# Graph attention and a mixture of experts on one core: context rows used as loaded, an order of steps for each engine, five places for weights

**Trace summary.** How to read it: one execution, slowest core, us unless ns; L and a number is a source line. 1 busy time by engine, 2 the same in 40 slices (tenths; PEclk the granted TensorE clock), 3 DMA queues, 4 the chain that set the end, 5 groups by cost and what they waited for, 6 DMA issues and landing times.

```text
span 543.5 us, 6487 instructions
## 1 busy us (share of the span) xinstructions
PE 447.3 (82%) x2363; PEld 343.4 (63%) x2363; DVE 290.3 (53%) x718; ACT 158.9 (29%) x274; POOL 126.5 (23%) x118
## 2 busy tenths in 40 slices
PE   0251697989959888997999999999998999999920
PEld 0220363444445566875789898888887888888810
DVE  5852738888965999768042253332443444343300
ACT  0231521433187201110122242333324233233320
POOL 0477200200000100000230343433133243332211
PEclk9996569899978999998985999999999999999985
DMA  8686160110126500000077977899979798977351
GB/s 256 159 193 187 25 232 0 78 77 2 77 103 232 172 10 11 0 2 0 26 136 253 263 214 243 246 287 283 300 211 322 239 290 248 313 242 229 36 89 12
DMA packets 41058, 85.56 MB, mean 157 GB/s; under 512 B 14496, under 2 KB 14496, under 8 KB 39488
## 3 DMA queue, kind: packets, MB, share of 16 engines
q1 hardware_dynamic: 32208, 67.74, 37.1%
q0 software_dynamic: 6720, 16.07, 15.2%
q10 hardware_dynamic: 2096, 1.31, 0.8%
HBM read 67.01 MB, written 18.10 MB: 157 GB/s over the span
## 4 chain that ended last, share of the span: by engine, by line
PE 65%; DVE 13%; DMA 8%; issue 5%; ACT 4%; another core or an unknown queue 3%; POOL 1%; ACTq 0%; DVEq 0%; POOLq 0%
PE bank L1268 19%; PE bank L1158 10%; PE bank L1160 10%; PE bank L1159 10%; PE bank L1216 8%; PE bank L1153 4%; DMA room<-rows_dram,tok 3%; PE bank L1199 2%; DMA out_dram<-ctx_buf,tok 2%; DMA out_dram<-room 1%; DVE ix L831 1%; PE bank L1185 1%; DMA xs<-in_x_dram 1%; DVE mx L829 1%
## 5 line engine op out<-in xcount | busy, mean ns | idle before, releaser
L1268 PE MATMUL bank<-e1r,ring 128*128 128x80 f32 x1024 | 126.1, 284 | 1.1 <-issue 1.1
L1268 PEld LDWEIGHTS bank<-e1r,ring 128*128 128x128 f32 x1024 | 124.9, 202 | 1.3 <-issue 1.2
L654 POOL DMA_INDIRECT out_dram<-ctx_buf,tok x32 | 49.8, 1556 | 155.2 <-DMA out_dram<-ctx_buf,tok 83.8
L1076 DVE SCALAR_TENSOR_TENSOR sg<-th,bank 128x160 f32<-128x160 f32 (+1 forms) x48 | 21.3, 443 | 119.6 <-ACT th L785 100.4
L785 ACT ACTIVATE th<-bank 128x160 f32<-128x160 f32 (+1 forms) x48 | 19.3, 402 | 163.2 <-PE bank L1160 82.2
L1084 DVE TENSOR_TENSOR down<-ring,down 128x1024 fp32r<-128x1024 f32 x32 | 39.2, 1223 | 46.0 <-ACT down L762 44.2
L1216 PE MATMUL bank<-w,h1T 128*128 128x512 f32 x128 | 59.1, 621 | 1.1 <-DVE sg L900 0.7
L624 POOL DMA_INDIRECT room<-rows_dram,tok x32 | 31.1, 972 | 94.2 <-ACT tok L672 84.8
L1216 PEld LDWEIGHTS bank<-w,h1T 128*128 128x128 f32 x128 | 25.1, 199 | 33.6 <-issue 30.9
L762 ACT ACTIVATE down<-ring 128x1024 fp32r<-128x1024 f32 x32 | 33.8, 1057 | 32.6 <-PE bank L1160 31.4
L1153 PE MATMUL bank<-ident,ring 128*128 128x128 f32 x48 | 8.5, 336 | 25.6 <-DMA ring<-n_L_ffn_shared_gate_dram 13.3
(11 more groups left out here) (171 smaller groups left out, 742.0 us busy)
## 6 DMA issues: line engine op xcount, KB each, us to landing
ring<-in_L_ffn_W_gate_dram SPq DMA_DIRECT2D x32, 512.0 KB
ring<-in_L_ffn_W_up_dram SPq DMA_DIRECT2D x32, 512.0 KB
ring<-in_L_ffn_W_down_dram SPq DMA_DIRECT2D x32, 512.0 KB
xs<-in_x_dram SPq DMA_DIRECT2D x4, 1024.0 KB, 6.3
out_dram<-xs SPq DMA_DIRECT2D x4, 1024.0 KB, 3.9
out_dram<-room POOLq DMA_DIRECT2D x4, 1024.0 KB, 8.0
rows_dram<-ctx_buf SPq DMA_DIRECT2D x2, 1024.0 KB, 5.3
rows_dram<-h1T SPq DMA_DIRECT2D x2, 1024.0 KB, 4.9
```

The lines of the kernel that those rows point to most:

```text
L654: pool.indirect_dma_start(out=out_rows, out_offset=bass.IndirectOffsetOnAxis(ap=tok[:, n:n + 1], axis=0), in_=ey[:, n % 3, :], in_offset=N ...
L1076: link(v.scalar_tensor_tensor(sg[:, i % 2, 0:cols], h, 1.0, bank[2 + i % 2][:, 0:cols], ALU.add, ALU.mult))
L1268: last = pe.matmul(bank[2 + i % 2][:, at:at + CAP], w[:, c, P * k:P * k + P], xgT[:, e % 3, c, :], start=(c == 0), stop=(c == KC - 1))
```

**Starting point.**

| what | value |
|---|---|
| median of three runs | 549.11 us |
| profiled execution, own time | 545.26 us |
| its span in the profile | 543.5 us |
| TensorE (PE) busy, share | 447.3 us, 82% |
| VectorE (DVE) busy | 290.3 us, 53% |
| ScalarE (ACT) busy | 158.9 us, 29% |
| GpSimd (POOL) busy | 126.5 us, 23% |
| moved by DMA | 85.56 MB, mean 157 GB/s |
| mean granted clock of TensorE | 0.921 |

**Computes.**

```python
def gat_layer(x, adj, W, a_self, a_neigh, b):
    feat = einsum('nf,hfo->hno', x, W)
    e = leaky_relu((feat*a_self).sum(-1)[:, :, None] + (feat*a_neigh).sum(-1)[:, None, :], 0.2)
    alpha = softmax(e - 1e10 * (1 - adj)[None], axis=-1)
    out = einsum('hnm,hmo->hno', alpha, feat) + b[:, None, :]
    return elu(transpose(out, (1, 0, 2)).reshape(N, 512))

# adj = layernorm(x): real numbers, 512 x 512 for each graph
z = gat_layer(gat_layer(ctx, adj, W0, ...), adj, W1, ...)    # ctx: 4 x 512 x 128
x = x + z
h = layernorm(x).reshape(2048, 512)
scores = sigmoid(h @ router_w.T)       # 32 experts; 3 of 8 groups, then the best 4 experts
# each expert takes its first 80 tokens
for e in range(32):
    Y[e] = (silu(h[tok[e]] @ W_gate[e]) * (h[tok[e]] @ W_up[e])) @ W_down[e]
out = x + scatter_add(Y * weight) + (silu(h @ shared_gate.T) * (h @ shared_up.T)) @ shared_down.T
```

**Modification.** The first layer now works on context rows as loaded (no gather). The second layer's result z (before the choice of rows, as elu + 1) is stored to DRAM, and GpSimd gathers its rows with an indirect DMA that adds them onto x in SBUF; the missing -1 is taken from the shared output. Each engine has its own written order of steps. The hidden unit of the shared part and of the experts uses Silu in place of Tanh and one VectorE operation fewer; the elu of the first layer uses one operation in place of two, with the columns' sums of W1 taken from the second bias. The check of the gap uses sums of squares of ScalarE in place of statistics of VectorE. Experts' weights have five places (two of them in areas that come free later), the rows are gathered six experts ahead, the rest of the shared units is spread over the first 26 experts, and the shared output has one buffer in place of two.

```diff
-RING = 3
+RING = 5
 XRING = 7
-AHEAD = 5
+AHEAD = 6
...
-        att_order = ["W0", "T0", "A0", "W1", "T1", "V0", "A1", "S0", "B0", "T2", "A2", "B1", "T3", "A3", "B2", "B3", "W2", "R0"]
...
+        before_choice = steps(
+            "C0 A0 A1 A2 C1 A3 O0 Z0 Z1 A4 A5 A6 W0 A7 Z2 C2 Z3 A8 A9 C3 Z4 N0 W1 W2 Z5 W3 F0 Z6 Z7 "
+            "A10 A11")
+        after_choice = steps(
+            "A12 R0 W10 A13 Z8 W11 W12 Z9 Z10 W13 W20 A14 A15 W21 W22 Z11 W23 Z12 X0 X1 Z13 Z14 Z15 "
+            "X2 X3 X4 G0 X5 S0 L0 X6 X7 S1 X8 G1 S2 L1 X9 X10 S3 X11 X12 S4 X13 X14 D0 X15 G2 G3 L2 "
+            "D1 L3 D2 D3 S5 S6 K0 S7 S8 D4 D5 M0 D6 D7 S9 T0 S10 S11")
+        shared_rest = steps("D8 D9 D10 D11 S12 S13 S14 S15 D12 D13 D14 D15")
...
-            while shared_rest and spent + weight[shared_rest[0][0]] <= total * (e + 1) / EXPERTS:
+            while shared_rest and spent + weight[shared_rest[0][0]] <= total * (e + 1) / (EXPERTS - 6):
...
+            def store_z(n):
+                g, t = n // TPG, n % TPG
+                sp.wait_ge(e_ready, n + 1)
+                sp.dma_start(z_dram[g].rearrange("(p t) d -> p t d", p=P)[:, t, :],
+                             zb(n)).then_inc(z_stored[n % ZRING], 16)
...
-            def gather_ctx(g):
-                pool.wait_ge(idx2_ready[g], 16 * TPG)
-                if g >= 2:
-                    pool.wait_ge(tp_full, G_STEP[f"T{g - 2}"] + 1)
-                for t in range(TPG):
-                    pool.indirect_dma_start(
-                        out=ctxg[:, g % 2, t, :], out_offset=None, in_=ctx_rows,
-                        in_offset=bass.IndirectOffsetOnAxis(ap=ix2[:, TPG * g + t:TPG * g + t + 1], axis=0)
-                    ).then_inc(ctxg_ready[g], 16)
+            def gather_z(g):
+                for n in range(TPG * g, TPG * g + TPG):
+                    pool.wait_ge(z_stored[n % ZRING], 16 * (n // ZRING + 1))
...
+                for t in range(TPG * g, TPG * g + TPG):
+                    pool.indirect_dma_start(
+                        out=xs[:, t, :], out_offset=None, in_=z_dram[g],
+                        in_offset=bass.IndirectOffsetOnAxis(ap=ix2[:, t:t + 1], axis=0),
+                        compute_op=ALU.add).then_inc(x1_ready[g], 16)
...
-            for u in adds:
-                kind, n = u
-                if kind == "Y" and n + AHEAD < EXPERTS:
-                    gather(n + AHEAD)
...
+            asked = AHEAD
+            for i in range(2, len(adds)):
+                n = next((n for kind, n in adds[i:] if kind == "Y"), EXPERTS)
+                if asked < min(n + AHEAD + 1, EXPERTS):
+                    gather(asked)
+                    asked += 1
+                add(adds[i])
...
-                    link(v.tensor_scalar(e1[:, n % 2, :], he[:, n % 2, :], 1.0, -1.0, ALU.min, ALU.add))
-                    v.tensor_tensor(h1T[:, g % 2, c, :], e1[:, n % 2, :], hr[:, n % 2, :], ALU.add).then_inc(h1_ready, 1)
...
+                v.scalar_tensor_tensor(h1T[:, g % 2, c, :], he[:, n % 2, :], 1.0, hr[:, n % 2, :], ALU.min,
+                                       ALU.max).then_inc(h1_ready, 1)
...
-                link(v.scalar_tensor_tensor(e1[:, n % 2, :], th[:, n % 2, :], 1.0, sg[:, n % 2, :], ALU.min, ALU.max))
-                v.scalar_tensor_tensor(xs[:, n, :], e1[:, n % 2, :], -1.0, xs[:, n, :], ALU.add,
-                                       ALU.add).then_inc(x1_ready, 1)
+                v.scalar_tensor_tensor(zb(n), zb(n), 1.0, sg[:, n % 2, :], ALU.min, ALU.max).then_inc(e_ready, 1)
...
-                link(v.scalar_tensor_tensor(sg[:, i % 2, 0:cols], h, 1.0, bank[2 + i % 2][:, 0:cols], ALU.add, ALU.mult))
-                v.scalar_tensor_tensor(h, sg[:, i % 2, 0:cols], 0.5, up, ALU.mult, ALU.mult).then_inc(gu_free, 1)
+                v.tensor_tensor(h, h, up, ALU.mult).then_inc(gu_free, 1)
```

More of the change, by code:

```diff
@@ L228, in xattn_moe @@
         mixed_part += shared_rest + [("Y", EXPERTS - 1)]
-        units = first_part + mixed_part
+        units = after_choice + mixed_part
         hidden_no = {u: i for i, u in enumerate(u for u in units if u[0] in "SE")}
@@ L308, in held, with all_in, all_out @@
             eng.sem_inc(g_held)
+        def all_in(eng):
+            eng.drain().then_inc(g_in, 1)
+            eng.wait_ge(g_in, 5)
+        def all_out(eng):
+            eng.drain().then_inc(g_out, 1)
+            eng.wait_ge(g_out, 5)
         def slow_sync(sp):
-            loads = stores = consts_in = 0
+            loads = stores = 0
+            all_in(sp)
             with sp.Fori(0, TILES) as i:
@@ L464, in slow_tensor @@
                     for c in range(kc):
-                        last = pe_e.transpose(bank[0][:, P * c:P * c + P], g_x[:, P * c:P * c + P], ident[:, :])
+                        last = pe_e.transpose(bank[0][:, P * c:P * c + P], g_x[:, 0:P] if layer == 0 else g_x[:, c:D:KC],
+                                              ident[:, :])
                     last.then_inc(g_pe, 1)
@@ L468, in slow_tensor @@
                     for c in range(kc):
-                        last = pe_e.matmul(bank[1][:, :], g_xT[:, c, :], w[:, c, :], start=(c == 0), stop=(c == kc - 1))
+                        last = pe_e.matmul(bank[1][:, :], g_xT[:, c, :], w0[:, :] if layer == 0 else w1[:, :, c, :],
+                                           start=(c == 0), stop=(c == kc - 1))
                     last.then_inc(g_pe, 1)
@@ L483, in slow_tensor, with choose @@
                     last.then_inc(g_pe, 1)
-                dve, act, loads = dve + S_ROUNDS * DVE_S, act + S_ROUNDS * ACT_S, loads + S_ROUNDS * 96
-        def unless_one_hot(eng, slow=None):
+                dve, act, loads = dve + S_ROUNDS * DVE_S, act + S_ROUNDS * ACT_S, loads + S_ROUNDS * 16 * S_LOADS
+        def choose(eng, slow):
             eng.wait_ge(flag_ready, 1)
@@ L558, in _, with rows_and_rest_of @@
                              xn[g % 2][:, :, :]).then_inc(rows_x[g % 2], 16)
-                if g == 1:
-                    store_x1(GRAPHS - 1, x1_stored[GRAPHS - 1])
-            sp.wait_ge(tp_full, G_STEP[f"W{RING - 1}"] + KC)
-            load_gate_up(RING - 1)
-            load_down(RING - 1)
+            def rows_and_rest_of(z):
+                for kind, n in steps("x0 z8 z9 x1 z10 r0 z11 z12 z13 r1 z14 z15 x2 x3 r2 r3"):
+                    if kind == "z":
+                        z(n)
+                    elif kind == "x":
+                        sum_stored(n)
+                    else:
+                        store_rows(n)
+            sp.wait_ge(flag_ready, 1)
+            one_hot = sp.value_load(fast_flag[0:1, 0:1], min_val=0, max_val=1)
+            with sp.If(one_hot == 0):
+                for i in range(ZRING):
+                    sp.wait_ge(z_stored[i], 16 * ((SETTLED - 1 - i) // ZRING + 1))
+                slow_sync(sp)
+                all_out(sp)
+                rows_and_rest_of(drop_z)
+            with sp.Else():
+                rows_and_rest_of(store_z)
+            for i in range(ZRING):
+                sp.wait_ge(z_stored[i], 16 * ((TILES - 1 - i) // ZRING + 1))
+            sp.wait_ge(tp_full, G["W", 20 + KC - 1] + 1)
+            sp.wait_ge(gu_full, hidden_no["S", KC - 1] + 1)
+            sp.wait_ge(tp_full, G["G", 0] + 1)
+            load_gate_up(3)
+            sp.wait_ge(e_ready, TILES)
+            sp.wait_ge(tp_full, G["L", GRAPHS - 1] + 1)
+            load_down(3)
+            sp.wait_ge(y_full, first_hT_used)
+            for e in range(3):
+                load_gate_up(e)
+                if e == 2:
+                    sp.wait_ge(wd_ready, GRAPHS // 2)
+                load_down(e)
             for g in range(GRAPHS):
@@ new lines, in issue @@
+            def issue(step):
+                kind, n = step
+                if kind == "i":
+                    store_idx(n)
+                elif kind == "j":
+                    gather_idx2(n)
+                elif kind == "g":
+                    gather_z(n)
+                elif kind == "w":
+                    power(n)
+                elif kind == "y":
+                    rows_iota()
+                elif kind == "d":
+                    add(adds[n])
+            for step in steps("i0 j0 i1 j1"):
+                issue(step)
@@ new lines, in _ @@
+            pool.wait_ge(consts, 5)
+            for g in range(2):
+                pool.wait_ge(idx2_ready[g], 16 * TPG)
+            after = steps("g0 g1 w0 i2 j2 i3 w1 j3 g2 g3 w2 w3 y0 d0 d1")
+            pool.wait_ge(flag_ready, 1)
+            one_hot = pool.value_load(fast_flag[0:1, 0:1], min_val=0, max_val=1)
+            with pool.If(one_hot == 0):
+                slow_pool(pool)
+                all_out(pool)
+                for step in after:
+                    if step[0] not in "ij":
+                        issue(step)
@@ L621, in gather @@
+            with pool.Else():
+                for step in after:
+                    if step[0] == "g":
+                        pool.wait_ge(idx2_ready[step[1]], 16 * TPG)
```

(129 more changed lines are left out.)

795 lines of the change are left out of this document (357 added, 438 removed), and 10 rows, old and new, of tables (scale, turns).

**After the run.** New time over old: 0.8687, so faster.

The kernel after takes 472.71 us (median of 10 runs, 471.59 to 479.25) and the kernel before 545.0 us (median of 10, 542.09 to 549.17). The ratio is 0.8687 with a 95% interval of 0.8643 to 0.873: 72 us or 13% less. The forecast was 504 us. The profiled execution took 477.36 us with a span of 475.2 us.

The account below looks back on a forecast made before the run. The prediction took TensorE to bound the kernel from about 60 us on, with idle time at the head before that. Its terms summed as 549 - 31 - 8 - 3 - 8 - 2 + 7 = 504 us, range 482 to 530.

Parts of the forecast that it names:

- VectorE's removed work: In attention, some 29 us fewer VectorE operations, with less idle time and a better clock, were to give about 8 us.
- its three terms: In attention: statistics of x (16 x 690 ns), sum of x (16 x 692 ns), 426 ns in each of sixteen first-layer pieces.
- one operation in each shared unit: In the shared units, one VectorE operation fewer each was to give about 3 us.
- The head: In the first 60 us, TensorE's idle time was to fall from 46 to some 15 us, a gain of 31 us.
- The clock: In attention, a better clock was counted only together with less idle time, about 8 us for both.
- The tail: At the end, the last shared add would no longer delay the last two experts' adds, for about 8 us.
- The places for weights: In the expert stage, five places for weights were to bring at most 2 us, as TensorE is nearly full there.
- The new waits: Round trip of z, ScalarE table changes between Silu and Tanh, and a less covered routing chain were to cost 7 us.

Follow-up runs that it names:

- e1r: Not a run: a buffer that a VectorE tensor_scalar reads and writes, mean 422 ns, in the kernel with the work put back.

**Why the prediction was wrong.**

The kernel went from 545.0 to 472.7 us, where 504 us (482 to 530) had been predicted. The direction and the place were right, the size was too small by 31 us. Of these, 4 us lie in the time of the kernel before, which stood at 549.1 us by three runs and at 545.0 us by ten; the other 27 us are gain that was not foreseen (45 us forecast, 72 us measured). The main cause of the measured 72 us is that the part before the experts was bound by two things in turn, and the change took both away: the head of the kernel, where TensorE's first layer waited for a chain from x and for VectorE to find all maxima first, and some 31 us of VectorE work inside attention. With both put back into the new kernel it took 531.5 us, 59 of the 72 us. Alone, the head (positions waited for, maxima first) cost 27 us (499.4 us) and VectorE's work, with one operation in each hidden unit, 40 us (512.5 us).

**VectorE's removed work: the step that failed.** The prediction took off 29 us of VectorE work in attention (its three terms come to 28.9 us, and to 31.8 us with the small aggregates that it counts in, 16 of 182 ns) and one operation in each shared unit, and wrote down 8 and 3 us for them, since it took TensorE for the engine that binds from 60 us on and saw in VectorE's work only what is left of its idle time. Put back alone, this work cost 40 us; put back on top of the returned head, 32 us (531.5 against 499.4 us). Up to the first shared unit, put back alone, VectorE's busy time grew by 30.7 us and the unit came 29.8 us later. Each elu piece and each split of a transpose lies in a chain TensorE -> ScalarE -> VectorE -> TensorE, with two buffers, and TensorE takes its steps in one fixed order; that this is why the work counts in full is argued from the code, and fits its waits for VectorE in that kernel (11.4 us for the split of transposed weights, 4.5 us for elu pieces). The profile of the kernel before showed VectorE busy for 13.3 to 13.8 of 15 us (the third busy time) in every stretch from 90 to 150 us:

```profile
90.00:105.00 15.00, 12.06 (x25) 5.24 (x24) 13.80 (x33) 6.26 (x10) 4.06 (x2) 0.77 0.17 70
105.00:120.00 15.00, 13.42 (x35) 6.01 (x34) 13.31 (x22) 5.79 (x9) 0.00 (x0) 1.00 0.05 20
120.00:135.00 15.00, 14.30 (x39) 6.29 (x38) 13.27 (x41) 4.48 (x7) 1.19 (x1) 1.00 0.12 50
135.00:150.00 15.00, 15.00 (x45) 7.14 (x45) 13.67 (x37) 3.31 (x5) 1.01 (x1) 1.00 0.17 71
```

This figure stood in the prediction and was then not used as the bound of the stage. The share of TensorE was read as the limit of the stage, and from 60 to 105 us part of that share was work at a lower clock (0.61, 0.86 and 0.77).

**The head.** The prediction counted 46 us of idle time in the first 60 us and 15 us left, so 31 us of gain. The trace shows 6 us left, a gain of 40 us of idle time, and the first layer begins at 7 us. Taken to the end of the kernel, 27 us came back with the wait for the positions and the old order of x on VectorE. The mechanism was right, but it was two things. In the old kernel, context rows loaded plainly, without the gather, gave 24 us (520.7 us). In the new kernel, VectorE's old order alone (all maxima first) cost 22 us (495.1 us), and the wait for the positions on top of it 4 us more (499.4 us). The order in which VectorE takes up its work was as much the cause as the dependency. That the dependency was worth more in the old kernel fits its longer chain there: the second graph's context rows were transposed only at 58.5 us, where the wait put back ends at 30.7 us.

**The clock.** The prediction gave no number of its own to it. TensorE's busy time fell by 15.4 us, though its work is nearly the same: the columns' sums add 3.7 us of matmuls, and those of the gap's check take 3.3 us less. Before, the granted clock was 0.50 from 45 to 65 us, 0.54 from 95 to 100 us and 0.50 from 155 to 160 us, each time in or behind a stretch in which TensorE was idle (12.8 of 15 us, 2.9 of 5 us and 3.7 of 5 us), and 0.50 to 0.58 from 70 to 80 us, behind and among matmuls of one column; after, the row shows 1.00 in all of the first 120 us. The matmuls of the first layer took 855 ns in the mean before and 691 ns after. So a wait inside the work can cost twice, once as idle time and once as slower work behind it: of the 29.8 us that VectorE's work, put back alone, cost up to the first shared unit, 7.3 us were TensorE's own longer busy time. It is not so for every wait. The first six matmuls of the first layer took 5.20 us in the kernel after, where TensorE starts at once, and 5.51 us in the kernel where it first waits 30.7 us for the positions: the long wait made them hardly slower. And the clock also falls without a long wait: at the start of the experts it was 0.50 from 225 to 240 us after and 0.53 from 280 to 290 us before, in the kernel after behind a wait of 1.1 us and eight small transposes. The Trainium skill, TensorE: Matmul & The Clock Gate, "What's actually happening", says that an idle array falls to 1.2 GHz and a busy one rises to 2.4 GHz. The traces agree in both levels and in most of the falls; that at the start of the experts stands behind no idle time of note.

**The tail.** The prediction took off 8 us, since the last shared add would be out of the way of the last two experts' adds. It was wrong: the tail behind TensorE's last matmul was 21.3 us and is 23.5 us. Each add waits for the one before, and an expert's add takes 4.6 to 4.9 us in this chain, where TensorE brings a new one each 5.4 us; so the shared add of 10.7 us, issued at 418 us, still delays the end. With the old spread of the shared units, the old three places and rows gathered five experts ahead, the tail was 20.8 us and the ratio to the kernel before 0.8722 against 0.8687, no difference that the intervals allow to claim.

**The places for weights.** At most 2 us were predicted for the five places. The kernel with the whole old expert stage put back, places and all, was 1.9 us slower by the ratios, within the noise, and bears that out.

**The new waits.** The prediction put 7 us against the change, for the round trip of z, table changes and a routing chain with less cover. The chain of waits of the kernel after does run through this round trip from 60 to 122 us:

```profile
60.49 5.07 DMA z_dram<-ring
...
66.48 1.53 POOL xs L658
...
72.00 6.21 DMA xs<-z_dram,ix
...
112.28 7.18 DMA xs<-z_dram,ix
119.48 2.48 DVE bn L1038 x4
```

But TensorE has transposes, router and shared units to do meanwhile. The longest of its waits there is one of 2.8 us at 123 us, for VectorE's part of a hidden unit that stood behind the statistics of the last gathered rows, and its idle time from 60 us to the first expert fell from 24 to 11 us. The waits are real, a few microseconds of these 11, and smaller than what they replaced. ScalarE loads its table once more than before, for Silu, in 1283 ns; the router's Tanh behind it brings no further load.

**What stays open.** The last 14 us between the kernel with both put back (531.5 us) and the kernel before (545.2 us) were not taken apart. TensorE worked for 21.1 of the first 60 us with both put back and for 14.1 us in the kernel before, so some 7 us may belong to the gather of context rows, which stayed away. The finer order of weight transposes lies in the 14 us too, and at most a few microseconds of the expert stage. That the finer orders bring any of it is argued only.

**What to carry to other kernels.**

Ask of each stretch of the kernel which engine's chain sets its length, and test it by adding work to that engine. An engine that is busy for 75 to 90% in a pipeline of two buffers can bind it: here 30.7 us of VectorE work added to such a stretch made it 29.8 us longer. Where a dependency and an engine's order both hold back the first work, price them together: with VectorE's old order in place, the wait for the positions was worth 4 us. And a transfer moved ahead in a chain of serial adds frees the end only if the adds behind it are clearly faster than the work that feeds them; here they took 4.6 to 4.9 us against 5.4 us, and eight of them did not catch up.

**What the runs showed of the hardware.**

On VectorE, an operation on 128x512 f32 took 422 to 426 ns with one tensor and constants (tensor_scalar, its input and output in SBUF) and 685 to 692 ns with two tensors. These are the groups of the kernel with the work put back (busy us, mean ns, idle before):

```profile
L1036 DVE SCALAR_TENSOR_TENSOR ring<-ring,sg 128x512 f32<-128x512 f32 x10 | 6.8, 685 | 1.9 <-ACT ring L794 1.1 <-issue 0.8
L967 DVE TENSOR_SCALAR e1r<-e1r 128x512 f32<-128x512 f32 x15 | 6.3, 422 | 3.8 <-ACT e1r L788 3.6
```

So the change, which folds one operation of each kind into one of two tensors for the first layer's elu, saves the cheap one there. The Trainium skill, VectorE: DVE Perf Modes, "Mode 2×_2P — use both read ports for one tensor", says that fp32 tensor_scalar reads one tensor over both ports at twice the rate and tensor_tensor can't. The trace agrees in direction; the whole operation is shorter by a factor of 1.6.

An indirect DMA of GpSimd that adds rows from DRAM onto SBUF took 1528 to 1707 ns of GpSimd for 128 rows of 2 KB and landed 5.8 to 8.0 us after its issue, sixteen of them in the kernel. The adds onto DRAM took 1411 to 2149 ns of GpSimd.
